# Expert layers: ScalarE normalises three quarters and scales rank-0 rows; one-hot and bias constants read from PSUM, both ranks' one-hots built ahead of the passes

### What does this kernel compute?

```python
x = x + 0.5 * ffn(layernorm(x))          # 8 experts, top 2, capacity 512 tokens per expert and rank
x = x + attention(layernorm(x))          # recurrence over 512 steps, 16 heads of 8
x = x + 0.5 * ffn(layernorm(x))

def ffn(x):
    scores = softmax(x @ router_w)                       # 128 -> 8
    expert_weights, top_experts = top_k(scores, 2)
    for k in range(2):                                   # rank 0, rank 1
        y = dispatch_compute(x, top_experts[:, k])       # gather by expert, gelu(xe @ w1) @ w2, scatter back
        out = out + y * expert_weights[:, k]
    return out + bias
```

### What does the change do?

In the first layer DVE normalises only quarter 0; for quarters 1 to 3 it makes a scale and an offset, and ACT normalises with them. ACT also copies the constants `iota`, `tile` and half the bias into PSUM bank 7, and DVE reads them from there for the one-hots and the bias, in both layers. The one-hots of both ranks and the bias are done by DVE ahead of its first copy of the passes; `list_products(0)` moves from pass 0 to pass 2. The rank-0 rows are scaled by ACT from pass 12 on, and DVE adds them, a whole quarter at a time, after the output copies of passes 13, 14 and 15. The normalised rows share the memory of the attention stage's transposed rows.

```diff
--- before.py
+++ after.py
@@ -143,7 +143,7 @@
         self.share = sb("share", [P, NTILE])
         self.hi = sb("hi", [P, RANKS, NTILE])
         self.lo = sb("lo", [P, RANKS, NTILE])
-        self.low = sb("low_onehot", [P, NTILE, P], BF16)
+        self.low = sb("low_onehot", [P, RANKS, NTILE, P], BF16)
         self.high = sb("high_onehot", [P, RANKS, NTILE, 3, NBLK], BF16)
         self.found = sb("found", [P, RANKS, 3, NBLK])
         self.step = sem("route_step")
@@ -168,7 +168,7 @@
 
         sem = g.ffn_sem
         R = Placed(nc, ctx, name, sem)
-        xn = sb("normalised", [P, NTILE, D])
+        xn = g.xnT[:, :, :].rearrange("p b (q d) -> p (b q) d", d=D)
         cols = sb("cols", [P, 2, 4 * P])
         stat_work = sb("stat_work", [P, 8, NTILE])
         w1s = sb("w1", [P, 4, FF])
@@ -184,6 +184,7 @@
         psT = bank[0:2]
         logits = bank[4][:, 0:NTILE * E].rearrange("p (t e) -> p t e", e=E)
         place = [bank[5][:, k * NTILE * E:(k + 1) * NTILE * E] for k in range(RANKS)]
+        in_psum = {n: bank[7][:, lo:hi] for n, lo, hi in (("iota", 192, 320), ("tile", 320, 352), ("bias", 352, 480))}
         found = [bank[7][:, 3 * NBLK * k:3 * NBLK * (k + 1)] for k in range(RANKS)]
 
         step = sem("norm_step")
@@ -215,6 +216,8 @@
         pool_summed = sem("pool_tiles_summed")
         stored = sem("group_stored")
         zeroed = sem("zero_tile_made")
+        tables_ready = sem("tables_in_psum")
+        rows_scaled = sem("rank0_rows_scaled")
         xe_cleared = [sem(f"expert_rows_cleared{k}") for k in range(RANKS)]
         y_cleared = sem("outputs_cleared")
         first = load is not None
@@ -411,13 +414,12 @@
 
             def list_products(k):
 
-                if k:
-                    pe.wait_ge(y_ready, 4)
+                pe.wait_ge(y_ready, 4 if k else 2)
                 pe.wait_ge(R.rows_scaled, k + 1)
                 for t in range(NTILE):
                     if t % QT == 0:
                         pe.wait_ge(R.place_known, 4 * k + t // QT + 1)
-                    ins = nc.tensor.matmul(found[k], R.low[:, t, :], R.high[:, k, t, :, :].rearrange("p c h -> p (c h)"),
+                    ins = nc.tensor.matmul(found[k], R.low[:, k, t, :], R.high[:, k, t, :, :].rearrange("p c h -> p (c h)"),
                                            start=(t == 0), stop=(t == NTILE - 1))
                 ins.then_inc(R.listed, 1)
 
@@ -450,7 +452,10 @@
                 u = r % 2
                 if r >= 2:
                     pe.wait_ge(y_ready, r - 1)
-                if r in (1, 5):
+                if r == 1:
+                    pe.wait_ge(R.place_known, 8)
+                    pe.wait_ge(added, 4)
+                if r in (3, 5):
 
                     pe.wait_ge(R.list_step, 3 * (r // 4) + 1)
                 pe.wait_ge(h_ready, NF * (r + 1))
@@ -485,11 +490,27 @@
                 if r + 1 < NRUN:
                     up(r + 1)
                 down(r)
-                if r in (0, 4):
+                if r in (2, 4):
                     list_products(r // 4)
 
         @block.scalar
         def _(act):
+
+            def tables():
+
+                nc.scalar.activation(in_psum["iota"], g.c("iota"), ACT.Copy)
+                nc.scalar.activation(in_psum["tile"], g.c("tile"), ACT.Copy)
+                act.wait_ge(g.bias_loaded, 16)
+                nc.scalar.activation(in_psum["bias"], g.bias[:, :], ACT.Copy, scale=0.5).then_inc(tables_ready, 1)
+
+            def normalise_quarter(q):
+
+                act.wait_ge(offsets_ready, q)
+                for t in range(QT * q, QT * (q + 1)):
+                    ins = nc.scalar.activation(xn[:, t, :], g.x[:, t, :], ACT.Identity, bias=stat_work[:, 7, t:t + 1],
+                                               scale=stat_work[:, 6, t:t + 1])
+                    if t % 4 == 3:
+                        ins.then_inc(rows_ready, 1)
 
             def root(q):
                 act.wait_ge(var_ready, q + 1)
@@ -522,6 +543,7 @@
                     columns(n)
                 normalise(2)
                 root_of_last(2, g.x_scale)
+                tables()
                 for n in range(4, NG):
                     columns(n)
             else:
@@ -529,10 +551,14 @@
                 act.wait_ge(g.consts_loaded, 2 * 16)
                 for src, dst in (("tri", g.tri), ("ones", g.ones)):
                     nc.scalar.activation(dst[:, :], g.c(src), ACT.Copy).then_inc(g.copied, 1)
-                for n in range(NG):
-                    columns(n)
-                    if n % 2 == 1 and n // 2 + 1 < 4:
-                        root(n // 2 + 1)
+                for q in range(4):
+                    columns(2 * q)
+                    columns(2 * q + 1)
+                    if q < 3:
+                        root(q + 1)
+                        normalise_quarter(q + 1)
+                    if q == 1:
+                        tables()
             act.wait_ge(R.shift_known, 2 if attended else 4)
             nc.scalar.activation(R.raised[:, :, :], R.shifted[:, :, :], ACT.Exp).then_inc(R.exp_ready, 1)
             act.wait_ge(R.chosen[1], 1)
@@ -541,16 +567,25 @@
                 act.wait_ge(R.block_known, k + 1)
                 nc.scalar.activation(R.high[:, k, :, 2, :], R.high[:, k, :, 0, :], ACT.Copy, scale=g.c("part")).then_inc(R.rows_scaled, 1)
 
+            def scale_rows(q):
+
+                act.wait_ge(returned[q], 16)
+                act.wait_ge(R.weights_known, 1)
+                for t in range(QT * q, QT * (q + 1)):
+                    ins = nc.scalar.activation(rows[:, t, :], rows[:, t, :], ACT.Copy, scale=g.weight[:, 0, t:t + 1])
+                ins.then_inc(rows_scaled, 1)
+
             row_numbers(0)
+            row_numbers(1)
             for r in range(NRUN):
-                if r == 3:
-                    row_numbers(1)
                 for f in range(NF):
                     act.wait_ge(up_done, NF * r + f + 1)
                     if f == 0 and r >= 2:
 
                         act.wait_ge(down_done, r - 1)
                     nc.scalar.activation(hT[:, r % 2, f, :], ps_h[f][:, :], ACT.Gelu_apprx_tanh).then_inc(h_ready, 1)
+                if r >= 12:
+                    scale_rows(r - 12)
 
         @block.vector
         def _(dve):
@@ -573,6 +608,11 @@
             def variance(q):
                 dve.wait_ge(measured, q + 1)
                 variance_of_stats(nc, dve, norm, g.stats[:, quarter(q), :], stat_work[:, :, quarter(q)], var_ready)
+
+            def scales(q):
+                w = stat_work[:, :, quarter(q)]
+                scale_of_variance(nc, dve, norm, w, root_ready, q + 1)
+                V.scalar_tensor_tensor(w[:, 7, :], w[:, 0, :], -1.0, w[:, 6, :], ALU.mult, ALU.mult).then_inc(offsets_ready, 1)
 
             def normalise(q):
                 scale_of_variance(nc, dve, norm, stat_work[:, :, quarter(q)], root_ready, q + 1)
@@ -724,19 +764,19 @@
 
             def block_onehots(k):
                 shape = [P, NTILE, NBLK]
-                if k:
-                    dve.wait_ge(R.listed, k)
-                V.tensor_tensor(R.high[:, k, :, 0, :], g.c("tile").rearrange("p (o q) -> p o q", o=1).broadcast_to(shape),
+                if k == 0:
+                    dve.wait_ge(tables_ready, 1)
+                V.tensor_tensor(R.high[:, k, :, 0, :], in_psum["tile"].rearrange("p (o q) -> p o q", o=1).broadcast_to(shape),
                                 R.hi[:, k].rearrange("p (t o) -> p t o", o=1).broadcast_to(shape),
                                 ALU.is_equal).then_inc(R.block_known, 1)
                 dve.wait_ge(R.block_known, k + 1)
                 V.tensor_tensor(R.high[:, k, :, 1, :], R.high[:, k, :, 0, :],
-                                g.c("tile").rearrange("p (t o) -> p t o", o=1).broadcast_to(shape), ALU.mult)
-
-            def place_onehots(k, quarters):
+                                in_psum["tile"].rearrange("p (t o) -> p t o", o=1).broadcast_to(shape), ALU.mult)
+
+            def place_onehots(k):
                 shape = [P, QT, P]
-                for q in quarters:
-                    V.tensor_tensor(R.low[:, quarter(q)], g.c("iota").rearrange("p (o q) -> p o q", o=1).broadcast_to(shape),
+                for q in range(4):
+                    V.tensor_tensor(R.low[:, k, quarter(q)], in_psum["iota"].rearrange("p (o q) -> p o q", o=1).broadcast_to(shape),
                                     R.lo[:, k, quarter(q)].rearrange("p (t o) -> p t o", o=1).broadcast_to(shape),
                                     ALU.is_equal).then_inc(R.place_known, 1)
 
@@ -768,20 +808,22 @@
 
             def add_bias(q):
                 xq = g.x[:, quarter(q), :]
-                V.tensor_tensor(xq, xq, g.bias[:, :].rearrange("p (o d) -> p o d", o=1).broadcast_to([P, QT, D]),
+                V.tensor_tensor(xq, xq, in_psum["bias"].rearrange("p (o d) -> p o d", o=1).broadcast_to([P, QT, D]),
                                 ALU.add).then_inc(added, 1)
 
-            def weighted(k, q):
```

(61 more changed lines are left out.)

### What does the profiler show before the change?

One profiled execution on the slowest core, in us unless ns is written; L12 is line 12 of the kernel. 1 busy time (PEld: TensorE's weight loads), 2 busy tenths in 40 slices (PEclk: granted clock), 3 DMA queues, 4 the chain that ended last, 5 costly groups with the idle time before them and its releaser, 6 DMA issues. The chain is left out here.

```text
span 817.7 us, 9120 instructions
## 1 busy us (share of the span) xinstructions
PE 577.2 (71%) x2735; PEld 403.4 (49%) x2735; DVE 478.0 (58%) x1261; ACT 282.7 (35%) x516; POOL 578.1 (71%) x574
## 2 busy tenths in 40 slices
PE   2536999995575687787687877787780049999960
PEld 2523777774343445444445444564580027777750
DVE  5664333332843587888887887999868012432334
ACT  1113233231367465454645462431141013323310
POOL 1767777766369969898897989845216777777572
PEclk9999999998567689999998999998965569999985
DMA  9913455641404040404040413220120134546517
GB/s 313 408 60 107 129 159 160 194 139 42 103 0 116 1 103 14 115 2 116 8 109 13 103 42 75 59 59 0 40 65 32 51 112 128 160 128 193 167 44 208
DMA packets 79120, 83.35 MB, mean 102 GB/s; under 512 B 7540, under 2 KB 67619, under 8 KB 76000
## 3 DMA queue, kind: packets, MB, share of 16 engines
q1 hardware_dynamic: 70880, 66.49, 29.1%
q0 software_dynamic: 8192, 16.29, 5.9%
HBM read 53.90 MB, written 29.36 MB: 102 GB/s over the span
## 5 line engine op out<-in xcount | busy, mean ns | idle before, releaser
L1044 PE MATMUL att_ps_u<-att_Y_S,constants 128*128 128x256 f32 x256 | 94.2, 451 | 64.7 <-DVE att_Y_S L1596 64.1
L1044 PEld LDWEIGHTS att_ps_u<-att_Y_S,constants 128*128 128x128 f32 x256 | 41.2, 200 | 126.8 <-DVE att_Y_S L1596 124.6
L307 POOL DMA_INDIRECT dispatched_rows<-first_normalised,first_slot x64 | 67.0, 1047 | 39.9 <-DVE first_slot L667 21.9
L307 POOL DMA_INDIRECT dispatched_rows<-second_normalised,second_slot x64 | 66.4, 1037 | 40.8 <-DVE second_slot L667 21.6
L316 POOL DMA_INDIRECT expert_outputs<-second_y,second_put_rows x64 | 68.9, 1077 | 25.1 <-issue 18.5
L316 POOL DMA_INDIRECT expert_outputs<-first_y,first_put_rows x64 | 69.0, 1078 | 23.8 <-issue 18.3
L1612 DVE TENSOR_TENSOR att_Y_S<-att_ps_u,att_K_bar 128x256 f32<-128x256 f32 x128 | 54.0, 422 | 50.3 <-PE att_ps_u L1044 49.5
L553 ACT ACTIVATE second_hT<-second_bank 128x512 f32<-128x512 f32 x64 | 37.9, 597 | 110.1 <-PE second_bank L446 110.1
L1044 PE MATMUL att_ps_o<-att_Z_S,constants 128*128 128x256 f32 x256 | 74.5, 390 | 0.0
L1614 DVE TENSOR_REDUCE att_ps_states<-att_Y_S 128x64 f32<-128x320 f32 x128 | 63.3, 495 | 4.4
L1596 DVE TENSOR_TENSOR att_Y_S<-att_Y_and_decay,att_ps_states 128x320 f32<-128x320 f32 x128 | 62.3, 486 | 5.4 <-DVE att_ps_states L1614 0.5
(11 more groups left out here) (311 smaller groups left out, 1231.7 us busy)
## 6 DMA issues: line engine op xcount, KB each, us to landing
att_X_spread<-spread_columns SPq DMA_DIRECT2D x16, 1024.0 KB, 6.9
first_w<-in_L_ffn_w SPq DMA_DIRECT2D x32, 256.0 KB, 3.4
second_w<-in_L_ffn_w SPq DMA_DIRECT2D x32, 256.0 KB, 3.3
dispatched_rows<-first_expert_rows SPq DMA_DIRECT2D x4, 1024.0 KB, 9.2
expert_outputs<-first_expert_rows SPq DMA_DIRECT2D x4, 1024.0 KB, 16.2
first_expert_rows<-dispatched_rows SPq DMA_DIRECT2D x16, 256.0 KB, 3.9
second_expert_rows<-dispatched_rows SPq DMA_DIRECT2D x16, 256.0 KB, 3.9
second_normalised<-expert_outputs SPq DMA_DIRECT2D x8, 512.0 KB, 6.5
```

The lines of the kernel that those rows point to most:

```text
L307: nc.gpsimd.indirect_dma_start(out=g.xe_dram, out_offset=bass.IndirectOffsetOnAxis(ap=R.slot[:, k, t:t + 1], axis=0), in_=xn[:, t, :], in_ ...
L1044: return nc.tensor.matmul(out, w, x, start=start, stop=stop, skip_group_check=not (start and stop))
```

### What were the times without the change?

| | |
|---|---|
| median of 3 runs | 820.14 us |
| profiled execution, its own time | 819.52 us |
| span of that execution | 817.7 us |
| PE busy | 577.2 us (71%) |
| POOL busy | 578.1 us (71%) |
| DVE busy | 478.0 us (58%) |
| ACT busy | 282.7 us (35%) |
| POOL dispatches (L307), first / second layer | 67.0 / 66.4 us, 64 each |
| POOL scatters (L316), first / second layer | 69.0 / 68.9 us, 64 each |

### What was predicted before the run?

Each expert layer is bound first by POOL's 32 rank-0 dispatches, then PE's passes, last POOL's final scatters. Terms: -2.85 - 0.3 + 2 x 1 + 0.3 = -0.85 us, a little more for a faster loop: 818.6 us, range 813.5 to 823.5.

### Did it help?

New time over old: 0.9977, so close to no change.

The changed kernel takes 819.05 us (median of 12 runs, 818.29 to 820.28); the kernel before, timed beside it, 821.12 us (818.51 to 822.88). The ratio is 0.9977, 95% interval 0.9968 to 0.9986: 1.1 to 2.6 us faster, some 2 us. The profiled execution took 818.47 us (span 816.7).

A forecast was written before the change was run, and what follows sets the result against it.

The forecast's parts named there:

- Second layer's dispatches: Second layer, ahead of the passes: one operand in PSUM makes DVE leave POOL's three slowed rank-0 dispatches alone, 2.85 us saved.
- the slack: Second layer, DVE ahead of the passes: some 28 us, in which the added one-hots and bias hide.
- a new wait on VectorE: First layer: rank 0 could land 4 us earlier, but DVE's input copy starts at about 70 us; 0.3 us gained.
- VectorE's loop over the four quarters: First layer, DVE's quarter loop ahead of its first input copy: should end some 10 us earlier.
- The added work: First layer, DVE before its first input copy: second one-hots, about 7.1 us, and four bias adds, 1.16 us each.
- Late adds: End of each layer: rank-0 adds move behind the last two output copies, where no slack is left; 1 us charged per layer.
- ScalarE's three copies in the second layer: Second layer: ACT's three copies cost about 0.3 us.
- The strongest way to the other side: Ahead of the passes: PSUM doesn't free POOL, some eight more dispatches stretch by 1 us, about 826 us; no own chance.
- a faster loop: DVE's quarter loop running faster than assumed: a little more gain beyond the sum of -0.85 us.

### Why was the prediction right, and which term was off?

The main cause of the gain is the operand in PSUM. While VectorE compares two tables that both lie in SBUF, indirect DMA instructions that GpSimd starts under it take about 1 us longer; with one of the tables in PSUM they don't. In the second layer, where the 32 rank-0 dispatches stand straight ahead of the passes, three of them fell from 1.83 to 1.97 us to 0.97, and the series from 42.50 to 39.68 us. Putting the constants into PSUM alone, in the kernel before, brought 818.2 us against 821.1; putting them back into SBUF in the changed kernel brought 828.5 against 819.05. What ScalarE's normalising gives has no run of its own: that the first layer's rank-0 rows are sent 4.6 us earlier is read from the traces; with the constants in PSUM alone it is 1.1 us.

- **Second layer's dispatches, predicted -2.85 us: right.** -2.82 in the trace. The doubled one-hots and the bias adds did hide there: VectorE was done with them at 644.4 us, and its first input copy (of the first pass, out of PSUM, for which TensorE's first `up` products wait) came at 664.3. The forecast put the slack at some 28 us; before, VectorE stood idle 34.07 us ahead of that copy, after, 19.93.
- **First layer, a new wait on VectorE: right, its size too small.** The prediction let rank 0 land 4 us earlier and gave back all but 0.3 us, because VectorE would carry a second set of one-hots and the bias ahead of its first copy, starting it at about 70 us. Rank 0's last dispatch ended at 60.44 us instead of 65.05, and TensorE did stand idle 2.82 us on VectorE, but the copy came at 68.65: -1.68 us. The mis-sized term is VectorE's loop over the four quarters: it was to end some 10 us earlier and ended 11.6 earlier (last slots at 41.53 us, before at 53.12). The added work was sized well, 11.5 us measured against 7.1 + 4 x 1.16 = 11.7. With the forecast's own terms the copy would have started at 68.73 - 10 + 11.7 = 70.5 us (VectorE's one-hots ended at 68.73 before), so by its own terms 0.1 us was lost there, not 0.3 us gained. With the four bias adds (4.60 us) put back into the passes the copy came at 65.60 us and the kernel took 815.4 us.
- **Late adds, predicted +1 us per layer: right, +1.14.** Moving the rank-0 adds behind the last output copies puts them under the final scatters, one of which takes 1.99 us and another 1.19 to 1.21. From the last output copy to the last scatter it is 8.08 us, before 6.94. With the adds back behind passes 12 and 13 it is 6.94 again and the kernel took 816.8 us.
- **ScalarE's three copies in the second layer, predicted +0.3 us: wrong, 0.** From the first projection matmul of that layer to its first dispatch it takes 29.42 us in both kernels. After the copies ScalarE still waited 0.62 us for TensorE, as its timeline shows:

```profile
601.89 0.27 ACT L501 ACTIVATE second_bank<-constants 128x128 f32<-128x128 f32 x1
602.10 0.18 ACT L502 ACTIVATE second_bank<-constants 128x32 f32<-128x32 f32 x1
602.21 0.26 ACT L504 ACTIVATE second_bank<-half_bias 128x128 f32<-128x128 f32 x1
603.10 0.60 ACT L537 ACTIVATE second_cols<-second_bank 128x512 f32<-128x512 f32 x1 [0.62 <-PE second_bank L385]
```

- **The strongest way to the other side**, a PSUM operand that doesn't free GpSimd, was priced at 826 us. It isn't what happens, but its price can be read: the changed kernel with the copies in SBUF takes 828.5 us, 7.4 above the kernel before, where the forecast had 5.9. The forecast reckoned with some eight more stretched rank-0 dispatches; the trace has nine more (six and seven in the two layers, before one and three).

The sum of the prediction was -0.85 us, and its time, 818.6 us, allowed another 0.7 for a faster loop: -1.5 against the 820.14 us known then. With the terms as measured the sum is -1.68 - 2.82 + 2 x 1.14 = -2.22, and the times show -2.07. So the mechanisms were right and one term was too small. That 819.05 lies within 0.5 us of 818.6 is partly luck: timed again beside the changed kernel, the kernel before took 821.12 us, 1 us more than the forecast started from.

The gain was small because two parts of the change took back much of what the others gave: the bias adds ahead of the passes cost 3.05 us by the marks and 3.7 by the times, the late adds 2.3 and 2.2. No run has both put back at once.

### What carries over to other kernels?

When VectorE and GpSimd run side by side and GpSimd's indirect DMAs are on the path, put one input of each long two-input VectorE operation into PSUM; the copies by ScalarE are cheap (0.71 us for three tables here). The runs show it for one-hots and bias adds of 1024 elements per partition. Before work is moved ahead of a stage, look at who will wait last there: an engine freed of one wait can meet the next. Here TensorE's first transposes came 4.6 us earlier, and then it stood 2.8 us waiting for VectorE. And work that collides harmlessly in the middle of a stage, where slack absorbs almost 2 us, costs its full collision behind the last output.

### What did the runs show of the hardware beyond that?

- A string of short two-input operations treated two scatters differently. With the rank-0 adds back behind passes 12 and 13, sixteen adds of 128x128 with all inputs in SBUF (4.28 us, 0.27 each) ran from 777.82 to 782.10 us. The scatter that started at 778.67 took 1.12 us and was over at 779.79, in the middle of the string. The next one, from 780.10, took 2.85 us and ended at 782.95, 0.85 us after the last add, though the next boundary between two adds was at most 0.27 us away. Between operations of 1.16 us a dispatch came through at the next boundary: the dispatch at 628.72 us of the kernel before ended at 630.68, 0.9 us after the end of the second of four one-hots (627.47 + 2 x 1.16 = 629.79). The page "SBUF — State Buffer" of the Trainium skill, section "Who interferes with whom", speaks of single instructions; no run here tells why the second scatter was held to the end of the string and the first was not.
- TensorE began the passes at half its clock. In the second layer of the kernel before, TensorE had stood idle for 43.3 us ahead of the first transposes (665.02 us). The granted clock there is 0.50 (the 1.2 GHz level) up to 669.0 us and 1.00 (2.4 GHz) from then on, and the matmuls of 512 columns in the first `up` products start 0.85 us apart before that moment and 0.43 us after it. In the first layer the same two spacings appear, and the change falls between 70.3 and 75.1 us in the six profiles. Their clock records begin at just that moment; for the time before it a view reads 1.00 because no record is there, so the lower level in the first layer is inferred from the spacing.
- The moment of that rise sets how long the passes take to start. It came 3.1 to 10.2 us after the first transposes in the first layer, without order among the kernels, and the eight first `up` products took 4.24 to 6.24 us. From the first input copy to the first output copy it took 12.5 to 14.5 us; after that most passes took 7.44 us in all kernels, and 8.82 where the products for the row numbers lie in them. That is the size of the differences in question, so single profiles were read by the marks on either side of it. What sets the moment isn't shown.
- The attention stage, which nothing touched, took 380.5 us in the profile before and 381.2 to 382.8 in the five others, from the first rank-1 add to the second layer's first matmul. This is the main reason why the two spans differ by only 1.0 us and the medians by 2.07. The stage was shortest in the two profiles where it began latest (380.5 and 381.2 us, from 207.7 and 208.8 us) and longest in the two where it began earliest (382.7 and 382.8 us, from 205.4 and 204.1). Whether an earlier start lengthens it stays open, as six profiles are few; with the bias adds back in the passes the stage began 2.7 us earlier than in the changed kernel and by the medians the whole gain reached the end.
